# The second half's shared pass behind its routed pass, one scatter table per half, low weight halves on VectorE

## What was changed

In stage 0 the second half's routed pass comes ahead of its shared pass. The table of scattered rows exists once for each half, so the second half's scatters have no wait for the first half's loads; each table is filled with zeros first, the second one in eight pieces. All low halves of weights are made by VectorE. A dense chunk may overwrite expert weights as soon as the routed blocks that can use them are done. The order strings of all five engines are new.

```diff
-PASSES = [(SH, 0, 0), (RT, 0, 0), (SH, 0, 1), (RT, 0, 1), (SH, 2, 0), (RT, 2, 0), (SH, 2, 1), (RT, 2, 1),
+PASSES = [(SH, 0, 0), (RT, 0, 0), (RT, 0, 1), (SH, 0, 1), (SH, 2, 0), (RT, 2, 0), (SH, 2, 1), (RT, 2, 1),
...
         put("ACT", "w", "w1_hi", j)
-        put("ACT", "w", "w1_scale", j)
-        put("POOL", "w", "w1_lo", j)
+        put("DVE", "w", "w1_lo", j)
...
-    put("DVE", "a", "shared_add", 2)
+    put("DVE", "b", "shared_add", 3)
...
-        xs_dram = nc.dram_tensor("xs_dram", [SLOT_ROWS, 2 * D], F16).ap()
+        xs_dram = [nc.dram_tensor(f"xs_dram{h}", [SLOT_ROWS, 2 * D], F16).ap() for h in range(HALVES)]
...
         def piece_on_dve(g):
-            return g < NSH or g % 2 == 0
+            return True
...
+        def chunk_free(n):
+            last = ((n + 1) * CW - 1 - EXP0) // EW
+            return (HN // P) * (last + 1) // 2
...
                 elif name == "blank":
+                    h = int(n > 0)
+                    b = slice(4 * (n - 1), min(NBLK, 4 * n)) if h else slice(0, NBLK)
                     sp_.wait_ge(pool_consts, 4)
-                    sp_.dma_start(xs_dram.rearrange("(b p) c -> p b c", p=P),
-                                  y_sb[:, 0, 0, :].bitcast(F16).unsqueeze(1).to_broadcast([P, NBLK, 2 * D]))\
-                        .then_inc(blanked, 16)
+                    sp_.dma_start(xs_dram[h].rearrange("(b p) c -> p b c", p=P)[:, b],
+                                  zeros.unsqueeze(1).to_broadcast([P, b.stop - b.start, 2 * D]))\
+                        .then_inc(blanked[h], 16)
...
                 elif name == "send":
-                        pool.wait_ge(blanked, 16)
-                        if q:
-                            for k in range(XRING):
-                                pool.wait_ge(xs_loaded[k], 16 * xs_count(RT_PASSES[q - 1], NRT - 1 - (NRT - 1 - k) % XRING))
+                        pool.wait_ge(blanked[h], 16 * (BLANKS if h else 1))
...
-                    if n == EXP0 // CW:
-                        act.wait_ge(down_done, UNIT[7] + NRT)
+                    if n >= EXP0 // CW:
+                        act.wait_ge(down_done, UNIT[7] + min(NRT, chunk_free(n)))
...
+                elif name == "w1_lo":
+                    g = NW0 + n
+                    dve.wait_ge(w_hi, g + 1)
+                    dve.scalar_tensor_tensor(out=wlo[:, n * CW:(n + 1) * CW], in0=stage[:, g % SLOTS, :], scalar=W_SCALE,
+                                             in1=whi[:, n * CW:(n + 1) * CW], op0=ALU.mult, op1=ALU.subtract)\
+                        .then_inc(w_lo_dve, 1)
...
                 elif name == "combine":
-                        dve.wait_ge(x_added[h], added(2 * (q // 2)))
+                        if q != 1:
+                            dve.wait_ge(x_added[h], added(2 * (q // 2)))
...
                 elif name == "shared_add":
+                    if n == 3:
+                        dve.wait_ge(combined, 2 * HT * K0)
```

The first words of two of the order strings, before and after (`w` weights, `r` routing, `m` hidden values, `x` scatters, `l` low parts of hidden values, `c` gathers):

```diff
 DVE
-        "A2 B A C B D2 C A r2 B r w4 m2 w2 m2 w3 m2 w r B m2 C w2 m2 w r m2 C w2 r m2 r m2 r a w m2 r m w2 m2 w "
+        "A2 B A B C w C D2 r m r m r w3 A m w5 m B m w m w r2 w r m2 C w4 m2 w B m2 w4 C w3 m2 a m2 w2 m2 w2 m w "
 POOL
-        "A4 x2 l x l2 w x w l w3 l w l w3 l w2 l w2 l w l w l w l3 w l5 x l x l x l2 x l2 c2 l c l c l c l A c l "
+        "A3 l x3 l x l2 A l10 x l x l2 x l2 x l5 c2 l c l c l c l A c2 l c l2 A l5 P l P2 l P c P l P c P c P2 c "
```

More of the change, by code:

```diff
@@ L39 @@
 SLOT_ROWS = NBLK * P
+BLANKS = 8
 NRT = -(-NBLK // 2)
@@ L222, in make_threads @@
         put("ACT", "w", "w0_hi", g)
-        if g < NSH or g % 2 == 0:
+        if g < NW0:
             put("DVE", "w", "w0_lo", g)
@@ L228, in make_threads @@
         if g == NSH + 1:
-            put("SP", "b", "blank", 0)
+            put("SP", "w", "blank", 0)
+    for n in range(BLANKS):
+        put("SP", "b", "blank", 1 + n)
     put("SP", "w", "small", 0)
@@ L435, in build @@
         plo = carve(768).bitcast(F16).rearrange("p (b h c) -> p b h c", b=2, h=2)
+        zeros = scr[:, SCR - D:SCR].bitcast(F16)
         ss = sb("ss", [P, 4, 48])
@@ L488, in build @@
         sent = [sem(f"sent{h}") for h in range(HALVES)]
-        blanked = sem("blanked")
+        blanked = [sem(f"blanked{h}") for h in range(HALVES)]
         xs_loaded = [sem(f"xs_loaded{k}") for k in range(XRING)]
@@ L561, in piece_on_dve, with w_split @@
         def piece_on_dve(g):
-            return g < NSH or g % 2 == 0
+            return True
         def lo_count(g):
-            if g >= NW0:
-                return lo_count(NW0 - 1) + g - NW0 + 1
             return sum(piece_on_dve(i) == piece_on_dve(g) for i in range(g + 1))
+        def w_split(g):
+            return (w_lo_dve if piece_on_dve(g) else w_lo_pool), lo_count(g)
+        def chunk_free(n):
+            last = ((n + 1) * CW - 1 - EXP0) // EW
+            return (HN // P) * (last + 1) // 2
         def piece_at(g):
@@ L617, in piece @@
                     if g >= SLOTS:
[L618 to L621, removed]
+                        sp_.wait_ge(*w_split(g - SLOTS))
                     if g < NSH or g >= NSH + 2 * E0:
@@ L649, in piece @@
                         rows = slice((2 * b + j) * P, (2 * b + j + 1) * P)
-                        sp_.dma_start_transpose(xs_sb[:, 2 * k + j, :, :], xs_dram[rows, :])\
+                        sp_.dma_start_transpose(xs_sb[:, 2 * k + j, :, :], xs_dram[h][rows, :])\
                             .then_inc(xs_loaded[k], 16)
@@ L685, in piece @@
                     if n >= SLOTS:
-                        sp_.wait_ge(w_lo_pool, lo_count(g - SLOTS))
+                        sp_.wait_ge(*w_split(g - SLOTS))
                     sp_.dma_start(stage[:, g % SLOTS, :], w1_in[n]).then_inc(stage_loaded[g % SLOTS], 16)
@@ L700, in _ @@
             pool.memset(minus_half[:, :], -0.5).then_inc(pool_consts, 1)
-            pool.memset(y_sb[:, 0, 0, :], 0.0).then_inc(pool_consts, 1)
+            pool.memset(zeros, 0.0).then_inc(pool_consts, 1)
             pool.memset(ones16[:, :], 1.0).then_inc(pool_consts, 1)
@@ L738, in piece @@
                         pool.wait_ge(xr_lo, 2 * q + 2)
-                        pool.wait_ge(blanked, 16)
-                        if q:
-                            for k in range(XRING):
-                                pool.wait_ge(xs_loaded[k], 16 * xs_count(RT_PASSES[q - 1], NRT - 1 - (NRT - 1 - k) % XRING))
+                        pool.wait_ge(blanked[h], 16 * (BLANKS if h else 1))
                     for i in range(HT):
-                        pool.indirect_dma_start(out=xs_dram, out_offset=bass.IndirectOffsetOnAxis(
+                        pool.indirect_dma_start(out=xs_dram[h], out_offset=bass.IndirectOffsetOnAxis(
                             ap=pos[:, h, j, i:i + 1], axis=0), in_=xr[:, i, :], in_offset=None,
@@ L767, in piece @@
                                        ALU.subtract).then_inc(w_lo_pool, 1)
-                elif name == "w1_lo":
-                    g = NW0 + n
-                    pool.wait_ge(w_scaled, lo_count(g))
-                    pool.tensor_tensor(wlo[:, n * CW:(n + 1) * CW], stage[:, g % SLOTS, :], whi[:, n * CW:(n + 1) * CW],
-                                       ALU.subtract).then_inc(w_lo_pool, 1)
                 elif name == "p_lo":
                     pool.wait_ge(p_his[0], n + 1)
+                    if n == 1:
+                        pool.wait_ge(blanked[0], 16)
+                        pool.wait_ge(blanked[1], 16 * BLANKS)
                     pool.tensor_tensor(plo[:, n % 2, 0, :], prob[:, n % 2, 0, :], phi[:, n % 2, 0, :], ALU.subtract)\
@@ L840, in piece @@
                     act.wait_ge(down_done, n + 1)
-                    if m == 0:
-                        act.wait_ge(blanked, 16)
                     if m >= YRING:
@@ L861, in piece @@
                         act.wait_ge(down_done, UNIT[6] + NSH)
-                    if n == EXP0 // CW:
-                        act.wait_ge(down_done, UNIT[7] + NRT)
+                    if n >= EXP0 // CW:
+                        act.wait_ge(down_done, UNIT[7] + min(NRT, chunk_free(n)))
                     act.activation(whi[:, n * CW:(n + 1) * CW], stage[:, g % SLOTS, :], ACT.Copy, scale=W_SCALE)\
                         .then_inc(w_hi, 1)
-                elif name == "w1_scale":
-                    g = NW0 + n
-                    act.activation(stage[:, g % SLOTS, :], stage[:, g % SLOTS, :], ACT.Copy, scale=W_SCALE)\
-                        .then_inc(w_scaled, 1)
                 elif name == "ln_hi":
@@ L1006, in wait_shared @@
             def wait_shared(j):
-                pe.wait_ge(w_lo_dve, lo_count(j))
+                pe.wait_ge(*w_split(j))
             def wait_expert(e):
-                pe.wait_ge(w_lo_dve, lo_count(NSH + 2 * e))
-                pe.wait_ge(w_lo_pool, lo_count(NSH + 2 * e + 1))
+                pe.wait_ge(*w_split(NSH + 2 * e))
+                pe.wait_ge(*w_split(NSH + 2 * e + 1))
             def piece(name, n):
@@ L1024, in piece @@
```

(20 more changed lines are left out.)

## The computation

```python
x = x + 0.5 * _L0_ffn_ref(_layernorm(x), ...)   # stage 0: 16 experts, top 4, and a shared expert
x = x + _L0_attn_ref(_layernorm(x), ...)        # stage 1: causal attention, 16 heads of 16
x = x + 0.5 * _L0_ffn_ref(_layernorm(x), ...)   # stage 2: as stage 0, same weights
x = x + 0.5 * _L1_ffn_ref(_layernorm(x), ...)   # stage 3: 32 experts of width 96, top 8, some dropped
x = x + _L1_attn_ref(_layernorm(x), ...)        # stage 4: gated state space layer
x = x + 0.5 * _L1_ffn_ref(_layernorm(x), ...)   # stage 5: as stage 3

def _L0_ffn_ref(...):
    combine = (one_hot(topk_idx, E) * topk_w[..., None]).sum(1)
    shared = _silu_mul(x @ shared_gate_up.T, SI) @ shared_down.T
    shared = shared * sigmoid(x @ shared_gate_vec.T)
    # each expert e:  acc + (silu_mul(x @ w_gu[e].T, I) @ w_d[e].T) * combine[:, e]
    return shared + sparse
```

## Where the time went without the edit

| | |
|---|---|
| median of three runs | 994.18 us (990.6 to 996.01) |
| profiled execution | 983.99 us |
| its span on the core | 982.2 us |
| TensorE busy | 855.6 us (87%) |
| VectorE busy | 712.4 us (73%) |
| ScalarE busy | 500.0 us (51%) |
| GpSimd busy | 477.3 us (49%) |
| mean granted TensorE clock | 0.959 |

### One profiled run, no edit

The page is one execution under the profiler, slowest core; times in us unless marked ns, Lnnn a source line. Parts: engine busy times, 40 slices in busy tenths (PEclk is TensorE's granted clock), DMA queues, the critical chain, the costliest instruction groups (busy, mean ns, idle before and its releaser), DMA issues.

```text
span 982.2 us, 20723 instructions
## 1 busy us (share of the span) xinstructions
PE 855.6 (87%) x6872; PEld 557.1 (57%) x6872; DVE 712.4 (73%) x1392; ACT 500.0 (51%) x929; POOL 477.3 (49%) x464
## 2 busy tenths in 40 slices
PE   2767788999748899788889897899999899999997
PEld 1356666777424667647675554454566445665564
DVE  6897326988778888736447987888978777785554
ACT  2867553688515677536767852345333543333332
POOL 3865278424667344288825866532443224432322
PEclk9979999999559999999999998999999999999999
DMA  8796546632122224847965522111110211112221
GB/s 303 287 219 154 138 146 123 135 85 59 60 65 78 64 55 102 254 153 154 195 166 167 166 100 68 47 54 47 51 57 23 76 51 47 54 41 92 73 68 65
DMA packets 123267, 106.62 MB, mean 109 GB/s; under 512 B 75672, under 2 KB 97944, under 8 KB 123168
## 3 DMA queue, kind: packets, MB, share of 16 engines
q1 hardware_dynamic: 117024, 88.51, 32.1%
q0 software_dynamic: 6144, 16.79, 6.0%
HBM read 58.98 MB, written 30.02 MB: 91 GB/s over the span
## 4 chain that ended last, share of the span: by engine, by line
PE 60%; issue 7%; DVE 6%; POOL 3%; ACT 2%; DMA 2%; SPq 1%; POOLq 0%; DVEq 0%; ACTq 0%
PE ps L1063 24%; PE ps L1110 12%; PE ps L1038 7%; PE ps L1092 5%; PE ps L1254 2%; PE ps L1078 1%; PE ps L1177 1%; PE ps L1216 1%; PE ps L1211 1%; PE ps L1285 1%; DVE hid L1330 1%; DVE hid L1324 1%; POOL back L760 1%; PE ps L1274 1%; POOL xs_dram L745 1%
## 5 line engine op out<-in xcount | busy, mean ns | idle before, releaser
L717 POOL TENSOR_TENSOR hh<-hid,hh 128x512 f16<-128x512 f32 x120 | 143.5, 1198 | 238.7 <-ACT hh L829 238.4
L1324 DVE SCALAR_TENSOR_TENSOR hid<-gtanh,ps 128x512 f32<-128x512 f32 (+2 forms) x184 | 114.4, 622 | 160.4 <-ACT gtanh L808 145.8
L1063 PE MATMUL ps<-xhi,whi 128*128 128x512 f16 x480 | 186.8, 389 | 24.4 <-DVE hid L1324 20.1
L808 ACT ACTIVATE gtanh<-ps 128x512 f32<-128x512 f32 (+2 forms) x184 | 100.4, 545 | 204.7 <-PE ps L1063 169.3
L1063 PE MATMUL ps<-xlo,whi 128*128 128x512 f16 x480 | 186.5, 388 | 0.0
L1063 PE MATMUL ps<-xhi,wlo 128*128 128x512 f16 x480 | 186.1, 388 | 0.0
L1110 PE MATMUL ps<-whi,hh 128*128 128x256 f16 x960 | 174.5, 273 | 5.2 <-POOL hh L717 5.2
L1038 PE MATMUL ps<-whi,xs_sb 128*128 x992 | 130.5, 245 | 34.1 <-issue 23.6
L1338 DVE SCALAR_TENSOR_TENSOR hid<-hid,ps 128x512 f32<-128x512 f32 (+2 forms) x184 | 114.6, 623 | 28.9 <-PE ps L1038 12.2
L1110 PE MATMUL ps<-wlo,hh 128*128 128x256 f16 x480 | 131.0, 273 | 0.0
L829 ACT ACTIVATE hh<-hid 128x512 f16<-128x512 f32 x120 | 75.1, 626 | 95.1 <-DVE hid L1330 64.8
(11 more groups left out here) (208 smaller groups left out, 1587.4 us busy)
## 6 DMA issues: line engine op xcount, KB each, us to landing
ys_dram<-y_sb SPq DMA_DIRECT2D x60, 256.0 KB, 2.5
xs_sb<-c_dram SPq DMA_DIRECT2D x64, 192.0 KB, 2.7
scr<-w_in SPq DMA_DIRECT2D x28, 384.0 KB, 4.9
scr<-we_in SPq DMA_DIRECT2D x32, 304.0 KB, 4.6
xs_sb<-c_dram SPq DMA_DIRECT2D x64, 128.0 KB, 2.9
xs_sb<-c_dram SPq DMA_DIRECT2D x64, 64.0 KB, 2.7
xs_dram<-y_sb SPq DMA_DIRECT2D x1, 3968.0 KB, 15.0
scr<-ws_in SPq DMA_DIRECT2D x8, 384.0 KB, 7.1
```

The costliest lines, as they stand in the source:

```text
L717: pool.tensor_tensor(hlo[:, k, :], hid[:, k % 2, :], hhi[:, k, :], ALU.subtract).then_inc(lo_done, 1)
L808: act.activation(gtanh[:, n % 2, 0:w], ps[:, G_BANK, 0:w], ACT.Tanh, scale=0.5 / W_SCALE)\
L1063: mm = pe.matmul(ps[:, bank, :], w[:, off:off + P], a[:, kc, t0:t0 + HN], start=(i == 0), stop=(i == 3 * KC - 1))
L1324: dve.scalar_tensor_tensor(out=hid[:, k, 0:w], in0=gtanh[:, k, 0:w], scalar=1.0, in1=ps[:, G_BANK, 0:w], op0=ALU.add, op1=ALU.mult).then_i ...
```

## A guess before measuring

TensorE was taken as busy without a gap from about 650 us, leaving two reachable holes, the first 100 us and 250 to 300 us. Sum: 994 - 17 - 9 - 2 = 966 us, range 946 to 988.

## On the chip

The edit saved 2.8% of the run time.

| | before | after |
|---|---|---|
| median of the timed runs | 993.52 us (990.6 to 996.01) | 965.84 us (964.9 to 967.3) |
| profiled execution | 983.99 us | 967.3 us |
| its span | 982.2 us | 965.4 us |
| mean granted clock in it | 0.959 | 0.975 |

The ratio is 0.9724, 95% interval 0.9694 to 0.9754: 27.7 us faster.

The account below looks back on a forecast made before the run.

Parts of the forecast that it names:

- Start: First 100 us, where TensorE loses 43 us: cheaper expert low halves, earlier scatters and unqueued shared weights save 9 us.
- The gather hole: Stretch from 250 to 300 us, where TensorE loses 32 us: fetching the second half's rows earlier takes back 17 us.
- its rows can be fetched under the first half's attention: Step for 250 to 300 us: the second half's routed pass, put first with its own table, allows earlier fetches; 17 us.
- Dense weights: Dense stages: dense weights that follow routed blocks, not the whole routed pass, give 2 us more.
- From about 650 us on TensorE is busy without a gap: Kernel from about 650 us to its end: the change has nothing to save there.
- The strongest other way: Start: VectorE's low half stays 1,426 ns, seventeen more add 24 us, routed blocks wait; 1,003 us; chance of slower 0.10.

## Review

### Why the total was met and most of its terms were not

The forecast was 966 us and the kernel took 965.84 us (before: 993.52), but the sum was right because its errors cancelled. The main cause of the measured gain is the first dense pass (the first half's 24 chunks of stage 3): it went from 117.5 to 95.3 us, since VectorE, which was too full there, has less to do and is held up less. Two parts do it. The low halves of the dense weights are no longer made by GpSimd, whose subtractions kept VectorE's instructions waiting: with unused GpSimd subtractions of the same size put back into the changed kernel it took 982.99 us, 17.1 us more. And only 9 of the 28 low halves fall into that pass in place of 20, most of the others being made under the routed pass ahead of it: with the later dense chunks waiting for the whole routed pass again it took 981.73 us, 15.9 us more.

- **Start, 9 us forecast: failed.** The forecast took cheaper low halves and earlier scatters as time won. The low half was sized well (0.76 us estimated, 867 ns measured against 1,426). But cheaper pieces did not bring the start forward. TensorE's work in the first 100 us rose by only 1.5 us, and the second half's first pass began at 145.8 us, against 137.3 and 142.1 us in two profiles of kernels with the old start. ScalarE stood 17.6 us for expert weights to land (0.8 us before), the mean DMA share of the first 100 us is 0.97, and the first scatter went out at 28.7 us in place of 21.1, as the first table's zeros now come behind eight weight loads. Moving the second table's zeros behind most of the expert loads gave 968.4 us, no gain: the bytes were moved, not saved. That this sets the start is argued from these rows; no run took bytes away.
- **The gather hole, 17 us forecast: mis-sized.** From the last score exponential of the first half's attention to the first copied projection of the second it was 30.9 us (264.4 to 295.3) and is 26.9 us (273.1 to 299.9). The failing step is "its rows can be fetched under the first half's attention": most were, but the order of GpSimd ties them to pieces of attention, the last two began at 280.2 us, and the sums, the shared result and the LayerNorm still follow one by one. The attention itself began 8.5 us later, so that stage 2 began at 296.3 us, and not before the 286.2 and 290.0 us of two profiles with the old order.
- **Dense weights, 2 us forecast: mis-sized by 20 us, the term that carried the result.** The first dense pass won 22.2 us. The forecast saw that the change lets dense weights follow the routed blocks, but it looked for holes in TensorE's busy time and counted two. The first dense pass looked nearly full (102.6 us busy of 118) and was not: TensorE waited 13.0 us in it for VectorE's activation, and its mean clock there was 0.96 against 1.00 after. The forecast used the lengthening of VectorE beside GpSimd for the expert pieces, and not for the 20 dense pieces on GpSimd in this pass.
- **"From about 650 us on TensorE is busy without a gap": nearly right.** The second and third dense passes together went from 247.8 to 244.3 us. There was one gap, TensorE's wait of 3.3 us for a LayerNorm result of VectorE near 766 us, and it is 0.5 us now. Every run with the new order strings has 244.3 us and that 0.5, and those with the old ones 247.8 to 248.9 us and a wait of 3.3 to 3.7, so it goes with the order.
- **The strongest other way**, to a slower kernel, had a low half stay at 1,426 ns on VectorE even with GpSimd making none; it took 867 ns, so this did not come.

The account of the gain, by kernels that began the first dense pass at the same time, 525 us: with the low halves alone put on VectorE, the kernel before took 980.91 us, against 992.56 us beside it, a gain of 11.7 us. From there to the changed kernel it is 12.0 us by the spans, with 8.4 us in the first dense pass, 3.8 us in the two after it and 0.3 us given back at the end. The rest, some 4 us, lies between medians and profiles and is not placed. The parts do not simply add: early dense chunks in the kernel before, with the low halves on VectorE as well, brought the pass to 99.8 us and the kernel to 981.06 us, no further. Why is not shown; one wait of TensorE there, 2.50 us, was for a copy that stood behind two early conversions on ScalarE.

Open stays what the swapped passes, the second table and the expert low halves are worth one by one, as none was undone by itself. Together they bring nothing that the profiles show by the start of the dense passes.

### What to carry to other kernels

A nearly full TensorE is no proof that a stretch has nothing to give: look at what its short waits end on, and compare the mean length of an instruction in that stretch with its shortest one. Work on GpSimd that nothing waits for can still cost, where VectorE is full and reads both inputs from SBUF: 28 such pieces cost 17.1 us, and the eight of them under the routed pass did not make the dense pass start later (524.3 us against 524.9). And in a kernel with fixed orders an earlier start of one kind of work need not pay by itself: early dense chunks were worth 15.9 us in the new orders and nothing in the old ones.

### What the runs showed of the hardware

VectorE can stand still for a whole run of GpSimd instructions, not for one: two combines that together take 0.87 us elsewhere lasted 6.42 us while GpSimd made four subtractions back to back, 559.94 to 565.41 us. VectorE's instructions with one input in PSUM kept 680 to 687 ns beside all of it. When both engines made low halves of 128x608 at the same time, each took 1,426 ns on the mean, against 867 ns on VectorE when GpSimd had none. The Trainium skill, page "SBUF — State Buffer", section "SBUF: two separate sides", says that VectorE and GpSimd share a port pair which one of them holds for the whole of an instruction while the other is blocked, and that a VectorE instruction with two SBUF inputs takes part in it against a GpSimd instruction that reads SBUF. The trace agrees, with the instructions that did and did not get longer; in it the first of the two combines stood through all four of GpSimd's instructions, 6.02 us.
